# Moving centring to ScalarE, reordering the first attention's passes, and rounding ternary weights by clamp

### What does this kernel compute?

```python
def _layernorm(x, axis=-1, eps=1e-05):
    m = jnp.mean(x, axis=axis, keepdims=True)
    v = jnp.var(x, axis=axis, keepdims=True)
    return (x - m) / jnp.sqrt(v + eps)
...
# first attention
q = rmsnorm((hidden_states @ Wq).reshape(B, Sq, H, D), gq)
k = rmsnorm((encoder_hidden_states @ Wk).reshape(B, Skv, H, D), gk)
attn = jax.nn.softmax(jnp.einsum('bqhd,bkhd->bhqk', q, k) * scale, axis=-1)
out = jnp.einsum('bhqk,bkhd->bqhd', attn, v).reshape(B, Sq, H * D) @ Wo
...
# weights of the first feed-forward block (gate, val, out: 512 x 2048 each)
gamma_w = jnp.clip(jnp.mean(jnp.abs(w)), 1e-05, None)
w_dq = jnp.clip(jnp.round(w / gamma_w), -1.0, 1.0) * gamma_w
...
x = x + _L0_xattn_ref(_layernorm(x), ctx_1024, ...)
x = x + _L0_ffn_ref(_layernorm(x), ...)
x = x + _L1_xattn_ref(_layernorm(x), ctx_1024, mask, ...)
x = x + _L1_ffn_ref(_layernorm(x), ...)
```

### What was edited?

There are three edits. (1) In each of the three normalizations, the centring of a tile moves from DVE to ACT, as one activation with scale and bias; GpSimd makes the bias (minus mean times inverse root) by two more small instructions. (2) In a pass of the first attention GpSimd makes the first key root between the high halves of heads 2 and 3, not after both, and on ACT and DVE the second half of the attention output comes ahead of the first half of the queries. (3) A ternary weight is made by clamping to plus and minus the mean magnitude (DVE), scaling and adding a large constant that rounds (ACT), and taking the constant off (DVE, two pieces on GpSimd); four of twelve sums of magnitudes move from ACT to DVE, and the sum over partitions is a matmul with ones.

```diff
@@ -212,6 +214,11 @@
                 nc.gpsimd.tensor_scalar(group, mean_var[:, G * i:G * i + G, 1], EPS, None, ALU.add).then_inc(s_var, 1)
                 pool.wait_ge(s_var, i + 1)
                 nc.gpsimd.tensor_tensor(group, group, g.minus_half[:, 0:G], ALU.pow).then_inc(s_rstd, 1)
+                pool.wait_ge(s_rstd, i + 1)
+                away = shift[:, G * i:G * i + G]
+                nc.gpsimd.tensor_tensor(away, mean_var[:, G * i:G * i + G, 0], group, ALU.mult).then_inc(s_product, 1)
+                pool.wait_ge(s_product, i + 1)
+                nc.gpsimd.tensor_scalar(away, away, -1.0, None, ALU.mult).then_inc(s_shift, 1)
 
...
-            def center(i):
-                dve.wait_ge(s_aggr, G * i + G)
-                dve.wait_ge(s_rstd, i + 1)
-                for t in range(G * i, G * i + G):
-                    dve.wait_ge(s_turned, t + 1)
-                    nc.vector.tensor_scalar(xn[:, t % G, :], g.x[:, t, :], mean_var[:, t, 0:1], rstd[:, t:t + 1],
-                                            ALU.subtract, ALU.mult).then_inc(s_xn, 1)
-
...
             statistics(0)
             statistics(1)
             for i in range(last + 1):
-                center(i)
                 if i + 2 <= last:
                     statistics(i + 2)
                 if i == last and measure:
                     measure(dve)
-                if i >= 1:
-                    low(i - 1)
-            low(last)
+                low(i)
...
         @block.scalar
         def _(act):
-            with act.Fori(0, NT // G) as i:
-                for n in range(G):
-                    t = G * i + n
+            def center(i):
+                act.wait_ge(s_shift, i + 1)
+                for t in range(G * i, G * i + G):
+                    act.wait_ge(s_turned, t + 1)
+                    nc.scalar.activation(xn[:, t % G, :], g.x[:, t, :], ACT.Identity, bias=shift[:, t:t + 1],
+                                         scale=rstd[:, t:t + 1]).then_inc(s_xn, 1)
+
+            def high(i):
+                for t in range(G * i, G * i + G):
                     act.wait_ge(s_turned, G + t + 1)
-                    settle(act, s_passed)
-                    nc.scalar.activation(columns(HI, t), bank[n][:, :, :], ACT.Copy, scale=X_UP).then_inc(s_hi, 1)
+                    nc.scalar.activation(columns(HI, t), bank[t % G][:, :, :], ACT.Copy, scale=X_UP).then_inc(s_hi, 1)
+
+            center(0)
+            for i in range(1, NT // G):
+                for t in range(G * i, G * i + G):
+                    if t == G * i:
+                        act.wait_ge(s_shift, i + 1)
+                    act.wait_ge(s_turned, t + 1)
+                    nc.scalar.activation(xn[:, t % G, :], g.x[:, t, :], ACT.Identity, bias=shift[:, t:t + 1],
+                                         scale=rstd[:, t:t + 1]).then_inc(s_xn, 1)
+                    nc.scalar.activation(columns(HI, t - G), bank[t % G][:, :, :], ACT.Copy, scale=X_UP).then_inc(s_hi, 1)
+            high(NT // G - 1)
...
@@ -706,9 +718,9 @@
                 if A:
                     act_k(act, a, 1)
                     act_v(act, a, 1)
+                act_attention(act, i, 1)
+                if A:
                     act_qk(act, a, 0)
-                act_attention(act, i, 1)
-                if A:
                     act_qk(act, a, 1)
                 piece(2)
                 piece(3)
@@ -956,11 +968,11 @@
                 prepare(4)
                 if A:
                     dve_v(dve, a, 1)
-                    dve_qk(dve, a, 0)
                 prepare(5)
                 dve_attention(dve, i, 1)
                 prepare(6)
                 if A:
+                    dve_qk(dve, a, 0)
                     dve_qk(dve, a, 1)
                 prepare(7)
                 piece(1)
@@ -1098,9 +1110,10 @@
                         pool_norm(pool, a, h)
                 return
             pool_norm(pool, i, 2)
+            if A:
+                pool_root(pool, a, 0)
             pool_norm(pool, i, 3)
             if A:
-                pool_root(pool, a, 0)
                 pool_root(pool, a, 1)
                 pool_scale_k(pool, a, 0)
                 pool_scale_k(pool, a, 1)
...
@@ -1395,10 +1408,25 @@
             raw = early + [late[:, n, :] for n in range(12 - len(early))]
             part = q.sb("part", [P, 3, 4])
             part1 = q.sb("part1", [P, 3])
-            half = q.sb("half", [P, 2, 4])
-            s_part, s_part1, s_sum, s_dve, s_half, s_below, s_pool_below, s_w = (
-                q.sem(n) for n in ("part", "part1", "sum", "dve", "half", "below", "pool_below", "w"))
+            bound = q.sb("bound", [P, 3, 2])
+            ones = q.sb("ones", [P, P])
+            round_up = q.sb("round_up", [P, 1])
+            total = q.ps("total", [P, 4])
+            s_ones, s_part_act, s_part_dve, s_part1, s_sum, s_dve, s_bound, s_inside, s_rounded, s_w = (
+                q.sem(n) for n in ("ones", "part_act", "part_dve", "part1", "sum", "dve", "bound", "inside", "rounded", "w"))
             block = q.enter_context(nc.Block())
+
+            BY_DVE = (4, 5, 7, 10)
+            BY_POOL = (0, 1)
+
+            def of_dve(m):
+                return sum(n < 4 * m + 4 for n in BY_DVE)
+
+            def target(n):
+                return w[:, n // 4, n % 4 * F0:(n % 4 + 1) * F0]
+
+            def partial(n):
+                return part[:, n // 4, n % 4:n % 4 + 1]
 
             @block.sync
             def _(sp):
@@ -1408,55 +1436,85 @@
             @block.scalar
             def _(act):
 
-                for n in range(12):
+                def magnitude(n):
                     act.wait_ge(s_load[n], 16)
-                    nc.scalar.activation(w[:, n // 4, n % 4 * F0:(n % 4 + 1) * F0], raw[n], ACT.Abs,
-                                         accum_out=part[:, n // 4, n % 4:n % 4 + 1]).then_inc(s_part, 1)
+                    nc.scalar.activation(target(n), raw[n], ACT.Abs, accum_out=partial(n)).then_inc(s_part_act, 1)
+
+                def round_(n):
+                    act.wait_ge(s_inside, n + 1)
+                    nc.scalar.activation(raw[n], raw[n], ACT.Identity, bias=round_up[:, 0:1],
+                                         scale=bound[:, n // 4, 1:2]).then_inc(s_rounded, 1)
+
+                for n in (0, 1, 2, 3, 6):
+                    magnitude(n)
+                act.wait_ge(s_ones, 2)
+                for n in range(0, 4):
+                    round_(n)
+                for n in (8, 9, 11):
+                    magnitude(n)
+                for n in range(4, 12):
+                    round_(n)
+
+            @block.tensor
+            def _(pe):
+                pe.wait_ge(s_ones, 2)
+                for m in range(3):
+                    pe.wait_ge(s_part1, m + 1)
+                    nc.tensor.matmul(total[:, m:m + 1], ones[:, :], part1[:, m:m + 1], start=True,
+                                     stop=True).then_inc(s_sum, 1)
 
             @block.gpsimd
             def _(pool):
-                for m in range(3):
-                    pool.wait_ge(s_part1, m + 1)
-                    nc.gpsimd.partition_all_reduce(gamma[:, m:m + 1], part1[:, m:m + 1], P, RADD).then_inc(s_sum, 1)
-                    pool.wait_ge(s_half, m + 1)
-                    for k in range(2):
-                        nc.gpsimd.tensor_scalar(w[:, m, k * F0:(k + 1) * F0], raw[4 * m + k], half[:, 1, m:m + 1],
-                                                None, ALU.is_lt).then_inc(s_pool_below, 1)
+                nc.gpsimd.memset(ones[:, :], 1.0).then_inc(s_ones, 1)
+                nc.gpsimd.memset(round_up[:, :], ROUND).then_inc(s_ones, 1)
+                for n in BY_POOL:
+                    pool.wait_ge(s_rounded, n + 1)
+                    nc.gpsimd.tensor_scalar(target(n), raw[n], -ROUND, None, ALU.add).then_inc(s_w, 1)
+                pool.wait_ge(s_ones, 2)
 
             @block.vector
             def _(dve):
                 link = Chain(dve, s_dve)
 
-                def measure(m):
-                    dve.wait_ge(s_part, 4 * m + 4)
+                def magnitude(n):
+                    dve.wait_ge(s_load[n], 16)
+                    nc.vector.tensor_reduce(partial(n), raw[n], AX, ALU.add,
+                                            apply_absolute_value=True).then_inc(s_part_dve, 1)
+
+                def bounds(m):
+
+                    dve.wait_ge(s_part_act, 4 * m + 4 - of_dve(m))
+                    dve.wait_ge(s_part_dve, of_dve(m))
                     nc.vector.tensor_reduce(part1[:, m:m + 1], part[:, m, :], AX, ALU.add).then_inc(s_part1, 1)
-
-                def thresholds(m):
                     dve.wait_ge(s_sum, m + 1)
                     gm = gamma[:, m:m + 1]
-                    link(nc.vector.tensor_scalar(gm, gm, 1.0 / (D * F0), EPS, ALU.mult, ALU.max))
-                    link(nc.vector.tensor_scalar(half[:, 0, m:m + 1], gm, 0.5, None, ALU.mult))
```

(52 more changed lines are left out.)

### Where does the old version spend its time?

How to read it: one execution, slowest core, us unless ns; L and a number is a source line. 1 busy time by engine, 2 the same in 40 slices (tenths; PEclk the granted TensorE clock), 3 DMA queues, 4 the chain that set the end, 5 groups by cost and what they waited for, 6 DMA issues and landing times. The chain is left out here.

```text
span 2390.4 us, 46826 instructions
## 1 busy us (share of the span) xinstructions
PE 2029.8 (85%) x11842; PEld 1163.9 (49%) x11872; DVE 1576.2 (66%) x3642; ACT 1086.2 (45%) x2304; POOL 785.1 (33%) x1379
## 2 busy tenths in 40 slices
PE   2689889889999970499848999999999797999999
PEld 1345445445555540244436666666766453444444
DVE  7577777777776655799787868778676679312211
ACT  2445545655565543377633534445444475311211
POOL 1344545545454534556413333333333000000000
PEclk9799999999999985799969999999999898999999
DMA  4333433433234342000014332332222442000000
GB/s 158 85 60 68 103 73 75 97 80 74 53 71 115 70 123 88 40 0 0 6 48 101 84 69 62 102 59 62 54 56 60 111 116 64 1 18 12 7 18 18
DMA packets 367974, 152.93 MB, mean 64 GB/s; under 512 B 341824, under 2 KB 343872, under 8 KB 366336
## 3 DMA queue, kind: packets, MB, share of 16 engines
q1 hardware_dynamic: 367728, 151.73, 27.0%
q10 hardware_dynamic: 144, 0.00, 0.0%
HBM read 63.58 MB, written 4.21 MB: 28 GB/s over the span
## 5 line engine op out<-in xcount | busy, mean ns | idle before, releaser
L604 ACT ACTIVATE l0x_probs<-l0x_score,l0x_bias,l0x_gain_q 128x256 f32<-128x256 f32 x256 | 142.2, 565 | 248.7 <-DVE l0x_bias L751 248.1
L75 PE MATMUL l0x_out<-l0x_W,l0x_oT 128*128 (+1 forms) x768 | 190.8, 387 | 26.8 <-ACT l0x_oT L633 13.9
L604 ACT ACTIVATE l1x_probs<-l1x_masked,l1x_bias 128x256 f32<-128x256 f32 x256 | 127.7, 499 | 153.2 <-DVE l1x_halves L786 87.1
L75 PE MATMUL l1x_proj<-l_xT,l1x_W 128*128 (+1 forms) x1536 | 182.4, 276 | 16.1 <-DVE l1x_W L909 15.5
L75 PE MATMUL l0x_proj<-l0x_W,all_cT 128*128 (+1 forms) x768 | 179.6, 384 | 17.4 <-DVE l0x_W L909 17.4
L75 PEld LDWEIGHTS l1x_proj<-l_xT,l1x_W 128*128 (+1 forms) x1536 | 151.6, 99 | 50.5 <-DVE l1x_W L909 15.9
L1042 POOL TENSOR_SCALAR l1x_recip_up<-l1x_recip,l1x_mask_now 128x2 f32<-128x2 f32 x128 | 47.9, 375 | 378.7 <-DVE l1x_recip L767 280.8
L75 PE MATMUL l1x_out<-l1x_W,l1x_oT 128*128 (+1 forms) x768 | 171.1, 379 | 0.0
L75 PE MATMUL l0x_proj<-l0x_W,l_xT 128*128 (+1 forms) x768 | 171.0, 379 | 0.0
L786 DVE SCALAR_TENSOR_TENSOR l0x_halves<-l0x_probs,l0x_recip_up,l0x_halves 128x256 f16<-128x256 f32 x256 | 112.9, 482 | 52.4 <-POOL l0x_halves L1047 50.2
L2014 PE MATMUL f1w_sums<-f1w_hot,f1w_spread 128*128 128x344 f16 (+1 forms) x688 | 125.1, 333 | 22.9 <-DVE f1w_hot L1997 22.6
(11 more groups left out here) (230 smaller groups left out, 4396.9 us busy)
## 6 DMA issues: line engine op xcount, KB each, us to landing
f1w_idx<-in_gu_idxT SPq DMA_DIRECT2D x32, 344.0 KB, 4.7
l_stage<-in_wq SPq DMA_DIRECT2D x8, 1024.0 KB, 5.2
l_stage<-in_wo SPq DMA_DIRECT2D x8, 1024.0 KB, 9.2
f1w_idx<-in_down_idxT SPq DMA_DIRECT2D x42, 128.0 KB, 2.6
all_x<-in_x SPq DMA_DIRECT2D x4, 1024.0 KB, 13.2
f0w_late<-in_out_wT SPq DMA_DIRECT2D x4, 1024.0 KB, 10.9
out_x<-all_x SPq DMA_DIRECT2D x16, 256.0 KB, 2.0
l_stage<-in_gate_wT SPq DMA_DIRECT2D x3, 1024.0 KB, 5.3
```

Of the source, the lines that this page charges most:

```text
L75: mm = pe.matmul(out, lhs(a, k), rhs(b, k), start=first and n == 0, stop=last and n == len(passes) - 1)
L604: ins = nc.scalar.activation(probs[:, h % 2, qt, :], src, ACT.Exp, bias=bias[:, h, qt:qt + 1], scale=gain_q[:, qt, h:h + 1] if rms else -1 ...
```

### How fast was the old version?

| what | value |
|---|---|
| median of 3 runs | 2391.76 us (2390.96 to 2397.86) |
| the profiled execution's own time | 2392.32 us |
| its span | 2390.4 us |
| mean granted TensorE clock, share of full speed | 0.948 |
| PE / PEld busy | 2029.8 us (85%) / 1163.9 us (49%) |
| DVE / ACT / POOL busy | 1576.2 us (66%) / 1086.2 us (45%) / 785.1 us (33%) |

### What did the forecast say?

The prediction took TensorE's wait for turned keys to limit the first attention and ScalarE the changed weights stage. Gains of 34, 40 and 9 us sum to 83 us, giving 2309 us; it predicted 2310 us, range 2288 to 2342 us.

### Did it help?

The kernel now needs 3.8% less time.

The change makes the kernel faster: 2302.72 us (2299.98 to 2307.10) against 2391.96 us, a ratio of 0.9624 with a 95% interval of 0.9602 to 0.9646, or 89 us. The profiled execution's span is 2298.2 us against 2390.4 us.

The account below looks back on a forecast made before the run.

Parts of the forecast that it names:

- 34 us for the attention: First attention: TensorE's wait for the turned keys shortens by 1.1 us in each of 31 passes, 34 us in all.
- 40 us for the weights: Ternary weights: the stage of 81.2 us, with TensorE idle, becomes 41 us long, bounded by ScalarE, which gives 40 us.
- 9 us for the normalizations: Three normalizations: ScalarE, idle for 19.2 us, takes the centring from VectorE, some 3 us in each, 9 us in all.
- The root in the gap: First attention, GpSimd: first root (about 1.4 us) fills a 1.38 us gap; head 3's half 0.2 us later, keys 1.2 us earlier.
- The whole wait for the keys can go: First attention: TensorE's idle 1.19 us for the turned keys in a pass can vanish, and the pass itself shortens.
- The order on ScalarE and VectorE: First attention: output ahead of queries takes some more off TensorE's short waits, though scores need the queries too; no separate size.
- 20 passes of 1.9 us: Ternary weights: ScalarE's 8 magnitudes and 12 roundings, 38 us, bound the stage, with first clamps and one last subtraction added.
- GpSimd's two pieces free of cost: Ternary weights: GpSimd has time for its two pieces; VectorE's sums, clamps and subtractions take about as long as ScalarE's work.
- The feared way to slower: Head 3's later half delays each pass by a root, contention cancels the weights' gain: 2435 us; chance of slower 0.03.

### Why the prediction came out nearly right, and which of its steps were off

**What made the kernel faster.** Two things in about equal parts. In each of 31 passes of the first attention GpSimd's first key root, 1.43 us from its start to the next one's, left the loop that sets the pass: with that root alone put back behind head 3's step the kernel took 2345.15 us, in place of 2302.72 us. The normalizations and the ternary weights gave the other half: with both edits of the attention taken back, the kernel took 2344.59 us against 2389.82 us of the kernel before, 45 us less. By the traces 32 us of that are the weights and 11 us the normalizations; no run undoes one of them alone. In the stage of the weights VectorE had waited 25.6 us for GpSimd's comparisons and its sums over the partitions, and after the change it waits for no result of GpSimd's there.

Forecast were 2310 us, from 34 us for the attention, 40 us for the weights and 9 us for the normalizations. That the sum came within 7 us or so of the 2302.72 us measured is partly luck: the attention was put 7 us too low (against 41 us by the timed runs) and the weights 8 us too high, and the two misses cancel.

**The root in the gap: the mechanism held, the size was too small.** The forecast took 1.1 us for a pass, since head 3's step was to start 0.2 us late. It does not: it starts 11.99 us after the first score of a pass, 12.03 us before the change. It had waited 1.38 us there for an earlier transpose; now the root fills that time, and a wait is left in two passes alone, of 0.2 us. Over the whole attention GpSimd's waits for turned probabilities fell from 59 to 31. So the root's whole 1.43 us came out of a free pass, one of the last, in which no weights are prepared (23.73 us to 22.29 us). By the timed runs on one chip the early root, with the old order of the other steps, is worth 41 us (2344.59 to 2303.96 us), 1.3 us for each of 31 passes.

**"The whole wait for the keys can go" was wrong.** TensorE waited 40.4 us for the turned keys in all before and 32.8 us after; in a free pass 1.19 us became 0.47 us. A loop of several engines became shorter as a whole, and TensorE, one of its stations, still waits where the loop comes back to it. What went in TensorE's list of waits were the 25.7 us for the attention output, which the root seems to have nothing to do with; but they went with the early root alone, too, with the old order of steps. ScalarE's order puts the key halves ahead of the output, and with the early root they come earlier: ScalarE's wait for the scaled keys, 78.5 us in all before, was 37.6 us with the early root alone, and 76.9 us with the new order alone.

**The order on ScalarE and VectorE was credited with a gain and has none.** The forecast had the attention output ahead of the queries take more off TensorE's short waits. With this order undone the kernel took 2303.96 us, the same as with it (ratios to before of 0.9634 and 0.9624, with intervals that overlap). With the root late the order changes nothing either: 2345.15 us with the new one, 2344.59 us with the old. With the new order and the root late, the waits for the output fell by 14.7 us against the kernel before, to 11.0 us, and the wait for the keys rose by 16.3 us, to 56.7 us. A shorter wait ahead of a later one is only moved.

**The weights: 32 us in place of 40 us, as the wrong engine was taken for the limit.** The forecast had ScalarE set the end, with 20 passes of 1.9 us, and GpSimd's two pieces free of cost. The stage took 49.4 us, not 41 us. ScalarE ended its last rounding 6.4 us before the end, and VectorE was the limit, partly because of GpSimd: of VectorE's clamps, 1.34 us each, the one that started 0.15 us after a piece of GpSimd's took 6.42 us. With all subtractions on VectorE that clamp took 1.34 us, and the stage 45.2 us. Thus 4.2 us of the 8 us were GpSimd's, by one trace of each kernel, though it had only two of twelve subtractions. The other 4 us are, by the trace and not by a run of their own, VectorE's list: all ten of its subtractions stood behind its last clamp, 11.4 us from 878.5 to 889.9 us. The forecast saw that VectorE needs about as long as ScalarE; that VectorE's work waits for ScalarE's in between, and is done last, was left out of the sum.

That GpSimd's pieces are not free could be seen in the kernel before, in the same stage:

```profile
904.67 2.35 DVE L1452 SCALAR_TENSOR_TENSOR f_w<-l_stage,f0w_half,f_w 128x2048 bf16<-128x2048 f32 x1
...
917.76 8.08 DVE L1452 SCALAR_TENSOR_TENSOR f_w<-l_stage,f0w_half,f_w 128x2048 bf16<-128x2048 f32 x2 [7.16 <-POOL f_w L1423]
```

One such step took 2.35 us. Of the two from 917.76 us the first took 5.82 us, while GpSimd made a comparison of 5.4 us that had started at 917.7 us.

The Trainium skill, page "SBUF — State Buffer", section "Who interferes with whom", says that VectorE and GpSimd share one pair of ports to the on-chip memory, that a scalar operation of VectorE in one of its fast modes takes it for a whole instruction, and that whichever comes second "fully blocks"; a reduction of VectorE does not take it. The trace of the changed kernel agrees: the clamp that came second ended 1.08 us after GpSimd's piece (a piece of 5.49 us from 853.26 us), so that most of its own 1.34 us came behind the piece, and the reduction behind it took 2.27 us beside GpSimd's second piece, against 2.28 us without GpSimd.

**The normalizations: 11 us in place of 9 us, unevenly spread.** The three stretches that hold them became 4.9, 4.6 and 1.2 us shorter, where 3 us each were forecast. Centring moved 16 steps of 0.54 us from VectorE to ScalarE, where one takes 0.81 us. In the last one ScalarE's idle time fell from 19.2 us to 6.1 us, of which 5.3 us lie ahead of its first centring, and VectorE now waits 5.0 us for it, so the limit changed hands.

**The feared way to slower did not come.** It needed head 3's probabilities to be late by a root in each pass, and nothing won in the weights because VectorE and GpSimd contend. The probabilities are not late, as the gap ahead of them (1.38 us) was about as long as the root (1.43 us). The contention came, but took 4.2 us of a gain of 36 us.

**Left open.** The same attention code took 774.4 us in one profiled execution of the kernel before and 767.5 us in one of the kernel with both attention edits undone; nothing that was run tells why. Of the 6.9 us, 1.4 us lie in the first pass (27.59 against 26.18 us) and 1.7 us in the last six (143.30 against 141.56 us).

### What carries over to other kernels?

Where several engines hand work around in a loop, look for an idle gap of a station that is as long as a step which stands later in the loop on the same engine: moved into the gap, the step can be won in full, in every pass, as it was here. Do not add up the waits of the busiest engine to find what such a move is worth, and do not credit a change with a wait that it shortens, before asking which later wait grows: undo one edit at a time and read both rows. Where a stage is rebalanced over three engines, write down each one's list in order, with what it waits for; the last engine's tail counts, and a little help from GpSimd can cost VectorE more than it saves.

### What was not expected of the hardware?

One clamp of VectorE (128 x 2048, 32 bits) stood for 6.42 us behind one subtraction of GpSimd, where it takes 1.34 us, while a reduction of the same size took its usual 2.27 us beside GpSimd. On ScalarE a rounding whose scale and bias are read from columns of 128 x 1, written as 32 bits, took 2.08 us, where the magnitude of a 128 x 2048 piece, without such columns and written as 16 bits, took 1.89 us. The width need not be the reason: in the feed-forward block of the kernel before, 128 x 512 pieces written as 32 bits took 0.63 us without such columns (the gate's activation) and 0.80 us with both (the normalization).
